# Another order of values, denominators and projections in the attention half of a MetaFormer block

## What was changed

The ring's order of items becomes XT, V0, Q0, G0, MT23, K0, O, Q1, K1, V1, MT01, G1. Values of column 3 of a group move into the next group's iteration, right ahead of that group's values of column 0; values of columns 1 and 2 stand side by side behind the scores of column 3. The scores for the maximum of the next group's columns 0 and 1 come one place earlier. ScalarE and VectorE follow with their `gates`, `denominators` and `gate_values`. The prologue's items are reordered to the same parities.

```diff
-RING = ("XT", "G0", "V0", "Q0", "MT23", "K0", "O", "Q1", "K1", "V1", "G1", "MT01")
+RING = ("XT", "V0", "Q0", "G0", "MT23", "K0", "O", "Q1", "K1", "V1", "MT01", "G1")
 PAR = {item: k % 2 for k, item in enumerate(RING)}
-ACT_READS = ("XT", "G0", "V0", "Q0", "MT23", "K0", "Q1", "K1", "V1", "G1", "MT01")
+ACT_READS = ("XT", "V0", "Q0", "G0", "MT23", "K0", "Q1", "K1", "V1", "MT01", "G1")
 DVE_READS = ("XT", "Q0", "K0", "O", "Q1", "K1")
-PROLOGUE = ("XT'", "Q0'", "K1'", "K0'", "V0", "Q1'", "XT", "G0", "K1", "V1", "G1", "Q0", "K0", "Q1", "MT01")
+PROLOGUE = ("XT'", "Q1'", "Q0'", "K0'", "K1'", "V0", "XT", "G0", "K1", "V1", "Q0", "G1", "K0", "Q1", "MT01")
...
                     input_hi(count("XT"), u)
                 if span.follows:
-                    gates(*before, COLS - 1)
+                    gates(*before, 2)
+                if span.next1:
+                    project_v("V0", 1 - u, count("V0"))
+                exponentials(it, u, 0, span.first)
+                if span.next2:
+                    project_qk("Q0", u, count("Q0"))
+                if span.follows:
+                    gates(*before, 3)
                 if span.next1:
                     project_gate("G0", 1 - u, count("G0"))
-                exponentials(it, u, 0, span.first)
-                if span.next1:
-                    project_v("V0", 1 - u, count("V0"))
-                if span.next2:
-                    project_qk("Q0", u, count("Q0"))
                 maxima("MT23", 1, count("MT23"))
                 exponentials(it, u, 1, span.first)
                 if span.next2:
...
                 exponentials(it, u, 2, span.first)
                 if span.next2:
                     project_qk("K1", u, count("K1"))
-                gates(it, u, 1)
+                if span.next1:
+                    project_v("V1", 1 - u, count("V1"))
                 exponentials(it, u, 3, span.first)
                 if span.next1:
-                    project_v("V1", 1 - u, count("V1"))
+                    maxima("MT01", 0, count("MT01"))
+                gates(it, u, 1)
+                if span.next1:
                     project_gate("G1", 1 - u, count("G1"))
-                    maxima("MT01", 0, count("MT01"))
-                gates(it, u, 2)
...
-                if span.follows:
-                    denominators(*before, COLS - 1)
                 if span.next2:
                     input_lo(high("XT"), u)
                 column_max(it, u, COLS - 1)
                 if span.follows:
-                    gate_values(*before, COLS - 1)
+                    gate_values(*before, 2)
+                    denominators(*before, 3)
                 if span.next2:
                     project_qk("Q0", u, high("Q0"))
                 denominators(it, u, 0)
+                if span.follows:
+                    gate_values(*before, 3)
                 if span.next3:
                     layernorm_stats(*third)
                 elif span.next2:
...
                     project_qk("K0", u, high("K0"))
                 if span.follows:
                     residual(*before, count("O"))
-                gate_values(it, u, 0)
-                denominators(it, u, 1)
-                if span.next2:
-                    project_qk("Q1", u, high("Q1"))
                 if span.next1:
                     column_max(it, u + 1, 0)
                 if span.next2:
-                    project_qk("K1", u, high("K1"))
-                gate_values(it, u, 1)
+                    project_qk("Q1", u, high("Q1"))
+                gate_values(it, u, 0)
                 if span.next1:
                     column_max(it, u + 1, 1)
+                if span.next2:
+                    project_qk("K1", u, high("K1"))
+                denominators(it, u, 1)
                 denominators(it, u, 2)
                 if span.next1:
                     column_max(it, u + 1, 2)
...
                     dve.wait_ge(rank_ready, 1)
                     routed(0, 0, 1)
                     sort_logits(0, 0)
-                gate_values(it, u, 2)
+                gate_values(it, u, 1)
...
+                def attend_last_values():
+                    pe.wait_ge(prob_ready, after(*before, COLS, COLS))
+                    pe.wait_ge(gated_ready, after(*before, COLS, COLS - 2))
+                    values(1 - u, COLS - 1)
+
                 def next_scores(c):
                     if span.next1:
                         if c == 0:
...
                     transpose_input(u)
                 pe.wait_ge(max_done, after(it, u, COLS, COLS - 1))
                 scores_for_max(u, COLS - 1)
-                feature("G0")
+                value("V0")
                 attend_scores(0)
-                value("V0")
                 if span.next2:
                     pe.wait_ge(ring_dve, dve_read.of(it, u, "XT"))
                 feature("Q0")
+                if span.follows:
+                    attend_last_values()
                 if span.next1:
                     attend_values(0)
+                feature("G0")
                 pe.wait_ge(max_done, after(it, u, COLS, COLS))
                 bank_free(it, u, "MT23")
                 transpose_maxima("MT23", 1)
...
                     pe.wait_ge(gated_ready, after(*before, COLS, COLS))
                     bank_free(it, u, "O")
                     output_item(1 - u, ring[:, PAR["O"], :])
-                attend_values(1)
+                next_scores(0)
                 feature("Q1")
 
                 attend_scores(2)
-                next_scores(0)
                 feature("K1")
+                next_scores(1)
+                value("V1")
                 if not span.next1:
                     router(0, 0)
+
+                attend_scores(3)
+                attend_values(1)
                 attend_values(2)
-                next_scores(1)
-
-                attend_scores(3)
-                value("V1")
-                feature("G1")
-                next_scores(2)
                 if span.next1:
                     pe.wait_ge(max_done, after(it, u + 1, COLS, 2))
                     bank_free(it, u, "MT01")
                     transpose_maxima("MT01", 0)
+                next_scores(2)
+                feature("G1")
                 if not span.next1:
                     pe.wait_ge(dve_setup, DVE_SETUP_ALL)
                     pe.wait_ge(expert_lo_ready, 2)
                     up(0, 0)
-                attend_values(3)
+                    attend_values(3)
```

More of the change, by code:

```diff
@@ L274, in _ @@
                 sp.dma_start(stack[3 * HD:STACK_ROWS, u, 1, :, :], minus_ones[:, :]).then_inc(minus_in, 16)
-            sp.wait_ge(ring_dve, dve_read.prologue("Q1'"))
+            sp.wait_ge(ring_dve, dve_read.prologue("K1'"))
             build_stacks(0, 0, STACK_DMAS)
@@ L534, in iteration @@
                     project_qk("K1", u, count("K1"))
-                gates(it, u, 1)
+                if span.next1:
+                    project_v("V1", 1 - u, count("V1"))
                 exponentials(it, u, 3, span.first)
                 if span.next1:
-                    project_v("V1", 1 - u, count("V1"))
+                    maxima("MT01", 0, count("MT01"))
+                gates(it, u, 1)
+                if span.next1:
                     project_gate("G1", 1 - u, count("G1"))
-                    maxima("MT01", 0, count("MT01"))
-                gates(it, u, 2)
             input_hi(filled.prologue("XT'"), 0)
-            for item in ("Q0'", "K1'", "K0'"):
+            for item in ("Q1'", "Q0'", "K0'", "K1'"):
                 project_qk(item[:2], 0, filled.prologue(item))
             project_v("V0", 0, filled.prologue("V0"))
-            project_qk("Q1", 0, filled.prologue("Q1'"))
             input_hi(filled.prologue("XT"), 1)
@@ L552, in _ @@
             project_v("V1", 0, filled.prologue("V1"))
+            project_qk("Q0", 1, filled.prologue("Q0"))
             project_gate("G1", 0, filled.prologue("G1"))
-            for item in ("Q0", "K0", "Q1"):
+            for item in ("K0", "Q1"):
                 project_qk(item, 1, filled.prologue(item))
@@ L563, in _ @@
                 iteration(g // 2, g % 2)
-            gates(LOOPS - 1, 1, COLS - 1)
+            gates(LOOPS - 1, 1, 2)
+            gates(LOOPS - 1, 1, 3)
             def margin_tanh(it, u):
@@ L856, in _ @@
             layernorm_stats(0, 1)
-            for item in ("Q0'", "K1'", "K0'", "Q1'"):
+            for item in ("Q1'", "Q0'", "K0'", "K1'"):
                 project_qk(item[:2], 0, act_read.prologue(item))
@@ L875, in _ @@
             choose_two(0, 0)
-            denominators(LOOPS - 1, 1, COLS - 1)
-            gate_values(LOOPS - 1, 1, COLS - 1)
+            gate_values(LOOPS - 1, 1, 2)
+            denominators(LOOPS - 1, 1, 3)
+            gate_values(LOOPS - 1, 1, 3)
             residual(LOOPS - 1, 1, filled.of(LOOPS, 0, "O"), last_output)
@@ L1170, in _ @@
             pe.wait_ge(ring_dve, dve_read.prologue("XT'"))
-            feature_item("Q0", 0)
```

(15 more changed lines are left out.)

## The program it belongs to

```
x   = input, 1 x 128 x 128 x 128 (b, s, i, c)
xn  = layernorm(channel_layernorm(x)) * gamma + beta
Q, K, V = xn@Wq, xn@Wk, xn@Wv      # 8 heads of 32
G   = sigmoid(xn@Wg + bg)
attention over s, separately for each of the 128 positions i:
    attn = softmax(Q K^T / sqrt(32));  vals = attn V
x   = x + (G * vals) @ Wo + bo
t   = tokens of x;  n = layernorm(t)
t   = t + n + sum over the two best of 8 experts of
          weight * (gelu(n@w1[e] + b1[e]) @ w2[e] + b2[e])
```

## The kernel as it stood

| what | before |
|---|---|
| median of 3 runs | 1080.12 us (1079.57 to 1082.26) |
| the profiled execution's own time | 1081.09 us |
| its span in the profile | 1078.6 us |
| TensorE busy | 1040.4 us, 96% |
| VectorE busy | 837.4 us, 78% |
| ScalarE busy | 766.5 us, 71% |
| GpSimd busy | 621.0 us, 58% |
| mean granted TensorE clock | 0.993 of full speed |
| matmuls' share of the chain that ended last | 91% |

### Profiler output for the unedited kernel

One profiled execution on the slowest core, in us unless ns is written; L12 is line 12 of the kernel. 1 busy time (PEld: TensorE's weight loads), 2 busy tenths in 40 slices (PEclk: granted clock), 3 DMA queues, 4 the chain that ended last, 5 costly groups with the idle time before them and its releaser, 6 DMA issues.

```text
span 1078.6 us, 28515 instructions
## 1 busy us (share of the span) xinstructions
PE 1040.4 (96%) x9313; PEld 823.0 (76%) x9313; DVE 837.4 (78%) x2194; ACT 766.5 (71%) x1379; POOL 621.0 (58%) x533
## 2 busy tenths in 40 slices
PE   3799999999999999999988999999999999999998
PEld 2577777777777777777766888888888888888886
DVE  5577777777787777777865888888888888888875
ACT  2477777777777777778765777777777777777775
POOL 5525344353352443534324778777877787778774
PEclk9899999999999999999998999999999999999999
DMA  3554534545445345454420000000000000000000
GB/s 93 137 121 100 124 97 109 127 97 117 109 98 135 93 113 122 102 118 105 93 61 1 11 20 20 10 19 19 19 10 19 19 19 10 19 19 19 10 20 29
DMA packets 44749, 69.72 MB, mean 65 GB/s; under 512 B 8176, under 2 KB 11952, under 8 KB 44720
## 3 DMA queue, kind: packets, MB, share of 16 engines
q1 hardware_dynamic: 44016, 69.15, 26.1%
q10 hardware_dynamic: 704, 0.20, 0.2%
HBM read 10.31 MB, written 8.39 MB: 17 GB/s over the span
## 4 chain that ended last, share of the span: by engine, by line
PE 91%; ACT 2%; DVE 2%; SPq 2%; DMA 2%; issue 1%; POOL 0%; DVEq 0%; POOLq 0%
PE bank L1228 16%; PE bank L963 12%; PE bank L964 11%; PE bank L965 11%; PE bank L1012 6%; PE bank L1003 5%; PE bank L1251 5%; PE bank L995 5%; PE bank L1029 5%; PE bank L1015 5%; SPq L260 2%; PE bank L969 2%; PE bank L1059 1%; PE bank L1235 1%; PE bank L1208 1%; PE bank L1069 1%
## 5 line engine op out<-in xcount | busy, mean ns | idle before, releaser
L415 POOL TENSOR_TENSOR scaled_lo<-scaled_h,scaled_hi 128x512 fp32r<-128x512 f32 x192 | 248.6, 1295 | 115.8 <-ACT scaled_hi L579 115.8
L591 ACT ACTIVATE act_h<-bank,b_col 128x512 f32<-128x512 f32 x256 | 176.4, 689 | 134.4 <-PE bank L965 134.4
L919 DVE TENSOR_TENSOR scaled_h<-act_h,bank 128x512 f32<-128x512 f32 x256 | 175.8, 687 | 75.5 <-ACT act_h L591 60.3
L350 POOL TENSOR_TENSOR rstd<-var_eps,pow_half 128x4 f32<-128x4 f32 x32 | 32.6, 1020 | 290.0 <-DVE var_eps L659 289.7
L963 PE MATMUL bank<-t_hi,w_hi 128*128 128x512 f32 x448 | 194.0, 433 | 5.4 <-DVE t_lo L672 4.0
L964 PE MATMUL bank<-t_lo,w_hi 128*128 128x512 f32 x448 | 178.3, 398 | 0.0
L965 PE MATMUL bank<-t_hi,w_lo 128*128 128x512 f32 x448 | 178.2, 398 | 0.0
L684 DVE TENSOR_REDUCE row_max<-bank 128x8 bf16<-128x1024 f32 x128 | 155.8, 1217 | 25.7 <-PE bank L995 25.7
L579 ACT ACTIVATE scaled_hi<-scaled_h 128x512 fp32r<-128x512 f32 x256 | 159.0, 621 | 0.2 <-DVE scaled_h L919 0.2
L492 ACT ACTIVATE prob<-bank 128x1024 f32<-128x1024 f32 x128 | 131.0, 1024 | 37.0 <-PE bank L1003 36.9
L678 DVE TENSOR_TENSOR qk_parts<-bank,qk_parts 128x512 bf16<-128x512 f32 x128 | 88.2, 689 | 77.3 <-ACT qk_parts L469 77.3
(11 more groups left out here) (118 smaller groups left out, 2218.7 us busy)
## 6 DMA issues: line engine op xcount, KB each, us to landing
stack<-qk_parts SPq DMA_DIRECT2D x384, 128.0 KB, 2.4
xres<-in_x_dram SPq DMA_DIRECT2D x32, 256.0 KB, 2.9
out_dram<-result SPq DMA_DIRECT2D x32, 256.0 KB, 2.0
stack<-max_t SPq DMA_DIRECT2D x64, 4.0 KB
w_raw<-in_L_ffn_w_dram SPq DMA_DIRECT2D x1, 512.0 KB
wqkvg<-in_L_ffn_w_dram SPq DMA_DIRECT2D x1, 512.0 KB
wqkvg<-in_L_conv_Wq_dram SPq DMA_DIRECT2D x1, 128.0 KB, 5.1
wqkvg<-in_L_conv_Wk_dram SPq DMA_DIRECT2D x1, 128.0 KB, 5.7
```

What stands on the lines that cost most here:

```text
L415: nc.gpsimd.tensor_tensor(scaled_lo[:, e % RING_H, :], scaled_h[:, e % RING_H, :], scaled_hi[:, e % RING_H, :].bitcast(F32), ALU.subtract) ...
L591: nc.scalar.activation(act_h[:, e % 2, :], h_bank[:, 1 - e % 2, :], ACT.Gelu, bias=b1_col[:, e:e + 1]).then_inc(act_ready, 1)
L919: nc.vector.tensor_tensor(scaled_h[:, e % RING_H, :], act_h[:, e % 2, :], cb_bank[:, e % 2, :], ALU.mult).then_inc(scaled_ready, 1)
```

## Expected

TensorE was taken to bound the attention half. 10 us gained from exponentials, minus 5 for K0's wait, minus 2 for switches, plus 0 to 2 for pairs: about 4 us faster, 1077 us, range 1067 to 1089.

## On the chip

Run time went up by 1.1%.

| what | before | after |
|---|---|---|
| median | 1079.84 us (4 runs, 1078.95 to 1082.26) | 1091.10 us (4 runs, 1088.33 to 1096.14) |
| ratio to before | | 1.0106, 95% interval 1.0065 to 1.0146 |
| profiled execution's own time, span | 1081.09, 1078.6 us | 1091.28, 1089.1 us |
| granted TensorE clock, mean | 0.993 | 0.992 |
| one group in the steady stretch (22 groups, between starts of the transposed input) | 16.65 us | 16.86 us |

The changed kernel is 1.1% slower, about 11 us, with an interval that excludes both no change and the forecast.

A forecast was written before the change was run, and what follows sets the result against it.

The forecast's parts named there:

- That TensorE's order paces the groups and only waits count: Attention half: TensorE 90% busy or more, no matmul added or removed per group, so only short waits between matmuls pay.
- The gain of 0.3 us a group from values that no longer stand behind their exponentials: TensorE's values of columns 0 and 2: waits of about 0.2 and 0.1 us go, 10 us over 32 groups.
- The wait of K0 for G0's reader: K0 waits until ScalarE has read G0: 0.97 us, 0.25 a group more than now; 8 us, taken as 5.
- the 0.3 us for signals: Signals both ways around the gate's exponential, before K0: some 0.3 us added to its 0.67, making 0.97 us.
- deduction for hidden parts: K0's wait for G0's reader: the order of small pieces may hide part, so 5 us was taken, not 8.
- The switches between scores and projections: On TensorE, two more changes from scores to projections a group, about 0.04 us each, cost 2 us.
- what pairs of values would return: Pairs of values side by side on TensorE may return as much as the switches cost, 0 to 2 us.
- The path to a slower time: Values of column 1 behind column 3's scores delay maxima and stack loads: 0.5 us a group, 16 us, ending at 1090.

The follow-up runs named there:

- Two of these kernels that are the same up to the last group: Changed kernel with G0 ahead of the values of column 0, 1084.60 us; the same with the last group in the order of before, 1081.87 us.

## Looking back

### Why the prediction failed

The forecast was 4 us faster (1077 us, at most 1089); the kernel became 1.1% slower, 1091.1 us. The main cause is two waits that the new order puts into every group, 0.46 us together, while the waits that it takes away were 0.15 us: the scores for the maximum of column 3 wait for VectorE's maximum of column 2, and K0 waits for ScalarE to have read G0. With that maximum taken over half the keys and G0 put ahead of the values of column 0, the changed kernel took 1081.25 us, 9.85 us less, and a group 16.50 us instead of 16.86.

Point by point:

- **That TensorE's order paces the groups and only waits count** was right. Rid of most of their waits, the two orders cost nearly the same: a group took 16.50 us in the new order (short maximum, G0 ahead) and 16.49 us in the old one (short exponentials).
- **The gain of 0.3 us a group from values that no longer stand behind their exponentials** failed. This was 10 us of the sum, and 0.07 us a group (about 2 us) was there. The prediction compared the 0.43 us from the last projection to the values with the 0.23 us between two projections and called the difference waiting. But the step from a projection to values takes 0.32 us with nothing to wait for: after the change, values of column 3 started 0.32 us behind the projection although their exponential had ended 4.2 us earlier. With the exponentials of columns 0 and 2 halved, the old order gained 2.4 us in all, not 10, and half of its shorter step came from another wait, that of K0 for Q0's reader. The start of the values 0.12 us behind the end of the exponential was taken as proof of a wait; it showed at most the 0.1 us of that one instance.
- **The wait of K0 for G0's reader** was foreseen, and its net size was close: 0.73 us between the maxima and K0 became 0.85, so 0.12 us a group over what was waited before, where the sum's 5 us meant 0.16. The 0.3 us for signals in it stood on no row. In the changed kernel the gate's exponential (0.69 us) starts 0.11 us behind the maxima's transposes and K0 0.05 us behind its end, 0.16 us in all; the 5 us came close by a deduction for hidden parts that had no row either. Putting G0 one place earlier gave 6.5 us, more than the net price, since it also took away the 0.08 us that K0 had waited for Q0 in the old order.
- **The wait for column 2's maximum** was not in the sum. The old order had the maxima's transposes, the values of column 3 and the transposed input between column 2's scores and column 3's, 1.57 us, and the maximum was done 0.23 us ahead of the scores. The new one has only G1 and the transposed input there, 1.27 us, and a maximum takes 1.23 us plus 0.2 us until VectorE starts. That made 0.25 us a group. Halving the maximum removed it and gave 3.9 us in the new order (the rest was given back at V0), and nothing in the old one (1080.2 us against 1079.2).
- **The switches between scores and projections**, 2 us, and what pairs of values would return, 0 to 2 us, were to cancel at best. The 0.04 us taken for each switch stood on no row, and no run shows it by itself. The pairs returned a little more: without its waits the new order takes about 16.86 less 0.46, 16.40 us a group, the old one 16.65 less 0.16, 16.49 us, so 0.1 us a group in favour of the new order. It did not show in the kernel with both edits (16.50 us), since about 0.1 us was spent at V0 there.
- **The path to a slower time** named maxima and stack transfers that come late against the next group's scores, at 0.5 us in every group. In the steady stretch no such wait appears: ScalarE's exponential of column 3 did wait for its buffer (0.96 us idle), and TensorE waited neither for it nor for the stack. That this path ended at 1090 us, next to the measured 1091.1, is a coincidence: its maxima come late by way of ScalarE's buffer, and neither of the two waits does. In the first groups there are such waits: the changed kernel waited 5.5 us there for the stack's transfers, the kernel before 3.1, and from the first group's transposed input to the fifth's it took 73.4 us against 71.0. The other kernels in the new order took 71.8 to 73.6 us there, the two others in the old order 69.1 and 69.4. Two of these kernels that are the same up to the last group took 73.6 and 72.7 us, at a mean granted clock of 0.95 and 0.98 from 37 to 110 us, so nearly 1 us of such a difference can be another execution's. Start and end together cost 4.7 us of the 10.5 in the two profiles; that the transfers are the cause at the start is read from the trace and was not tried.

The sum as it should have stood, against before: 0.25 for the maximum, 0.12 net for K0, minus 0.07 for the exponentials, minus about 0.1 for the pairs, makes 0.2 us a group. In the two profiles it is 5.0 us over 24 groups, 0.7 us in the one behind them and 4.7 us at both ends, about 10.5 us.

### What to carry to other kernels

When work moves away from between two users of one buffer, recompute the cover of the buffer's reader: here a 0.77 us projection in the place of 1.1 us of transposed maxima and values behind a 1.23 us maximum cost 0.25 us, more than every wait that the move removed (0.15 us). Before a gap is called a wait, find the same pair of neighbours with its input long ready; only the difference between the two is to be won. An order that is good in the steady groups still has a price in the first and last ones, which a shorter step has to pay back.

### What the runs showed of the hardware

- The time from one matmul's start to the next depends on the kinds that meet, with no wait in play. From the start of eight bf16 score matmuls to other scores it was 0.46 us (kernel before) and to values 0.55 (changed kernel); from the last matmul of a projection to values 0.32 to 0.33 us, against 0.23 from one matmul of a projection to the next; from the start of the eight matmuls of the denominators to other values 0.43 us, to a projection 0.54 (both in the changed kernel).
- Waits of 0.2 us in TensorE's list leave no idle time in the view of waits for matmuls (it is empty from 110 to 500 us in both kernels), since records of neighbouring matmuls overlap. The Trainium skill, page "Perfetto Trace Analysis", section "Optimization Strategy", advises to look for gaps between slices on the limiting engine and for the semaphore behind them; here that view showed no gap in the steady groups, and the waits were found by the distance between starts, set beside the end of the work waited for.
- TensorE's granted clock was 1.00 from 110 to 500 us in every kernel here, so the steps of steady groups compare at one clock. It was at 0.5, the lower of the two levels, only within the first 60 us, between 570 and 605 us and in the last 5 us. In the kernel before it fell at about 579 us, behind a stretch in which TensorE waited for single results at the change to the expert half; at the lower level two 512-column matmuls of a projection started 0.43 us apart (583.16 and 583.59), at the upper one 0.23.
- A sum of single gains held where both waits were in series on TensorE: 0.14 and 0.22 us a group alone, 0.35 together.
